# Moving the value products and what follows them one slot later in the first attention stage

**Profile.** The page is one execution under the profiler, slowest core; times in us unless marked ns, Lnnn a source line. Parts: engine busy times, 40 slices in busy tenths (PEclk is TensorE's granted clock), DMA queues, the critical chain, the costliest instruction groups (busy, mean ns, idle before and its releaser), DMA issues. The chain is left out here.

```text
span 1157.9 us, 18872 instructions
## 1 busy us (share of the span) xinstructions
PE 918.1 (79%) x5686; PEld 617.3 (53%) x5687; DVE 570.1 (49%) x1290; ACT 450.0 (39%) x879; POOL 383.3 (33%) x725
## 2 busy tenths in 40 slices
PE   6688866886799999926777649997999977877763
PEld 4455544775666666714444415664666655545541
DVE  4778854674432212237998532221111125777774
ACT  4355534652132223205666422221222213555654
POOL 5656642455300000046875302110000022566550
PEclk9899987997599999966899869998999986797895
DMA  5599103011111111128310030001111110000002
GB/s 173 166 371 385 44 1 123 10 47 46 54 43 59 58 61 56 55 75 317 129 33 7 1 109 30 25 18 60 46 45 45 36 48 10 15 15 15 2 1 73
DMA packets 72860, 84.16 MB, mean 73 GB/s; under 512 B 8299, under 2 KB 64595, under 8 KB 72787
## 3 DMA queue, kind: packets, MB, share of 16 engines
q1 hardware_dynamic: 68179, 70.65, 18.2%
q0 software_dynamic: 4608, 12.59, 3.3%
HBM read 45.73 MB, written 37.49 MB: 72 GB/s over the span
## 5 line engine op out<-in xcount | busy, mean ns | idle before, releaser
L1718 PE MATMUL PS<-WE,tmp 128*128 x496 | 184.3, 515 | 0.0
L1334 DVE TENSOR_TENSOR tmp<-PS,tmp 128x352 f32<-128x352 f32 (+1 forms) x78 | 47.4, 608 | 264.7 <-ACT tmp L898 264.7
L573 POOL TENSOR_TENSOR tmp<-tmp,small 128x616 f32<-128x616 f32 x96 | 116.7, 1216 | 103.2 <-DVE small L1025 102.6
L898 ACT ACTIVATE tmp<-PS 128x352 f32<-128x352 f32 (+1 forms) x78 | 41.4, 531 | 217.7 <-PE PS L1718 217.7
L788 ACT ACTIVATE tmp<-PS 128x768 f32<-128x768 f32 x96 | 77.9, 811 | 114.5 <-PE PS L1500 113.1
L1718 PEld LDWEIGHTS PS<-WE,tmp 128*128 128x128 f32 x496 | 90.7, 193 | 59.3 <-issue 34.7
L1498 PE MATMUL PS<-ident,tmp 128*128 128x128 f32 x384 | 67.8, 305 | 45.8 <-POOL rsx L560 25.8
L1738 PE MATMUL PS<-WE,tmp 128*128 (+1 forms) x418 | 101.0, 380 | 2.1 <-DVE tmp L1346 2.1
L538 POOL DMA_INDIRECT WE<-ys,slot_u x32 | 32.7, 1021 | 203.0 <-DMA ys<-tmp 193.4
L1413 PE MATMUL PS<-ident,XN 128*128 128x128 f32 x208 | 40.8, 330 | 69.3 <-ACT XN L724 69.3
L724 ACT ACTIVATE XN<-X,SHIFTS,RSTDS 128x256 f32<-128x256 f32 x104 | 56.4, 592 | 79.8 <-POOL SHIFTS L518 79.8
(11 more groups left out here) (254 smaller groups left out, 1652.9 us busy)
## 6 DMA issues: line engine op xcount, KB each, us to landing
xs_regions<-WE SPq DMA_DIRECT2D x11, 1536.0 KB, 13.5
ys<-tmp SPq DMA_DIRECT2D x62, 128.0 KB, 1.7
WE<-in_L_w SPq DMA_DIRECT2D x16, 352.0 KB
tmp<-xs_regions SPq DMA_DIRECT2D x39, 128.0 KB, 2.0
WE<-in_L_rgT SPq DMA_DIRECT2D x8, 512.0 KB
WE<-in_L_ruT SPq DMA_DIRECT2D x8, 512.0 KB
WE<-in_L_rdT SPq DMA_DIRECT2D x8, 512.0 KB
tmp<-xs SPq DMA_DIRECT2D x23, 128.0 KB, 2.0
```

The lines of the kernel that those rows point to most:

```text
L573: pool.tensor_tensor(sc, sc, spread(mx[:, q], SK), ALU.add).then_inc(shifted, 1)
L1334: dve.tensor_tensor(HH[:, q, 0:F], PS[:, 2 * q + 1, 0:F], SL[:, q, 0:F], ALU.mult).then_inc(hh_ready, 1)
L1718: last = pe.matmul(PS[:, 2 * q + k, 0:F], XS[:, q, c], w, start=c == 0, stop=c == G - 1)
```

**Timings so far.**

| what | value |
|---|---|
| median of three runs | 1160.98 us (1159.98 to 1161.36) |
| the profiled execution: time, span | 1159.67 us, 1157.9 us |
| busy over the span: TensorE, VectorE, ScalarE, GpSimd | 918.1, 570.1, 450.0, 383.3 us |
| 80 to 100 us, inside the first attention: TensorE, VectorE, ScalarE, GpSimd busy, of 20 us | 16.96, 15.72, 10.67, 13.22 us |
| granted TensorE clock, 60 to 160 us | 1.00 |
| granted TensorE clock, 160 to 180 us, its last slots and the start of the next stage | 0.59 |

**Computes.**

```python
def _L0_xattn_ref(query, key, value, mask, attn_bias, w_q, b_q, w_k, b_k, w_v, b_v, w_o, b_o):
    Q = proj(query, w_q, b_q, query.shape[1])
    K = proj(key, w_k, b_k, key.shape[1])
    V = proj(value, w_v, b_v, value.shape[1])
    scores = jnp.einsum('bhqd,bhkd->bhqk', Q, K) / math.sqrt(D_K)
    scores = scores + attn_bias[:, None, :, :]
    pad = mask[:, None, None, :] == 0
    scores = jnp.where(pad, jnp.float32(-1000000000.0), scores)
    attn = jax.nn.softmax(scores, axis=-1)
    out = jnp.einsum('bhqk,bhkd->bhqd', attn, V)
    out = out.transpose(0, 2, 1, 3).reshape(query.shape[0], query.shape[1], D_MODEL)
    return out @ w_o.T + b_o

x = x + _L0_xattn_ref(_layernorm(x, axis=-1), ctx_1024, ctx_1024, mask, bias, ...)
x = x + _L0_ffn_ref(_layernorm(x, axis=-1), ...)
```

**Patch.** For the first attention alone, value products, output scaling, output projection, residual add with its statistics, the norm's steps, the normalising and the transposes of the normed rows come one slot later; the stage has one slot more. The other two attentions have a delay of zero. Scores, maxima, exponentials, sums, transposes of the weights, queries and the residual bias stay in their slots. A `range` that ends one later and conditions on the slot less the delay do all of it.

```diff
@@ -249,6 +249,7 @@
         FED_FROM = dict(a2="e1", a3="e2")
         SUM = dict(a0=0, a2=8, a3=16)
         LAYER = dict(a0=0, a2=1, a3=2)
+        LATE = dict(a0=1, a2=0, a3=0)
 
 
         def queries_slot(b):
@@ -294,7 +295,7 @@
 
         def slots_of(stage):
 
-            return range(gather_slot(0, 0, 0, 1) if stage in FED_FROM else 0, transpose_slot(B - 1) + 1)
+            return range(gather_slot(0, 0, 0, 1) if stage in FED_FROM else 0, transpose_slot(B - 1) + LATE[stage] + 1)
 
         def norm_order(stage):
 
@@ -562,7 +563,7 @@
                         if stage in FED_FROM:
                             pool.wait_ge(xn_ready, norms + order["in", b] + 1)
                         pool.tensor_tensor(x_of(b), x_of(b), repeat(rows[:, 1], T), ALU.add).then_inc(out_bias, 1)
-                    bd = batch_at(deviations_slot, s)
+                    bd = batch_at(deviations_slot, s - LATE[stage])
                     if bd is not None:
                         i = order["out", bd]
                         deviations_and_shifts(norms + i, bd)
@@ -571,7 +572,7 @@
                         pool.wait_ge(max_ready, u + 1)
                         sc = SC[:, s % 4].rearrange("p (h k) -> p h k", k=SK)
                         pool.tensor_tensor(sc, sc, spread(mx[:, q], SK), ALU.add).then_inc(shifted, 1)
-                    bt = batch_at(transpose_slot, s)
+                    bt = batch_at(transpose_slot, s - LATE[stage])
                     if bt is not None and stage == "a3":
                         pool.wait_ge(xn_ready, norms + order["out", bt] + 1)
                         pool.tensor_tensor(x_of(bt), x_of(bt), repeat(rows[:, 1], T), ALU.add).then_inc(biased, 1)
@@ -786,7 +787,7 @@
                         act.wait_ge(pt_psum, u0 + u + 1)
                         after(act, ot_ready, (u0 + u) // 2 - 1 if u >= 4 else 0)
                         act.activation(PT[:, u % 4], PT_PSUM, ACT.Copy).then_inc(pt_ready, 1)
-                    bn = batch_at(deviations_slot, s)
+                    bn = batch_at(deviations_slot, s - LATE[stage])
                     if bn is not None:
                         i = order["out", bn]
                         after(act, xt_psum, norms + i)
@@ -1049,7 +1050,7 @@
                     if s == 0 and stage == "a3":
                         for i in range(B // 2):
                             value_blocks(2, i)
-                    b = batch_at(residual_slot, s)
+                    b = batch_at(residual_slot, s - LATE[stage])
                     if b is not None:
                         if stage != "a3":
                             dve.wait_ge(out_bias, B * layer + b + 1)
@@ -1058,15 +1059,15 @@
                         reciprocal_sums(s - 2)
                     if 0 <= s < NU:
                         biased_scores(s)
-                    if s % 2 == 0 and 4 <= s <= NU + 2:
-                        scaled_outputs((s - 4) // 2)
+                    if (s - LATE[stage]) % 2 == 0 and 4 <= s - LATE[stage] <= NU + 2:
+                        scaled_outputs((s - LATE[stage] - 4) // 2)
                     if b is not None:
                         row_stats(norms + order["out", b], b)
                     b = batch_at(add_slot, s)
                     if b is not None and stage in FED_FROM:
                         add_gathered(stage, b)
                         row_stats(norms + order["in", b], b)
-                    b = batch_at(transpose_slot, s)
+                    b = batch_at(transpose_slot, s - LATE[stage])
                     if b is not None and stage == "a3":
                         dve.wait_ge(xn_ready, norms + order["out", b] + 1)
                         dve.tensor_reduce(amax[:, b:b + 1], XN[:, :, :], AX.XY, ALU.max, apply_absolute_value=True).then_inc(amax_taken, 1)
@@ -1540,16 +1541,16 @@
                         scores(s)
                     if s == 3:
                         pe.wait_ge(blocks_ready, 4 * (layer + 1))
-                    if 3 <= s < NU + 3:
-                        values(s - 3)
+                    if 0 <= s - 3 - LATE[stage] < NU:
+                        values(s - 3 - LATE[stage])
                     bq = batch_at(queries_slot, s)
                     if bq is not None and bq > 0 and stage != "a2":
                         queries(bq)
-                    bo = batch_at(out_proj_slot, s)
+                    bo = batch_at(out_proj_slot, s - LATE[stage])
                     if bo is not None:
                         out_projection(bo)
-                    for slot_of, which in ((in_transpose_slot, "in"), (transpose_slot, "out")):
-                        bt = batch_at(slot_of, s)
+                    for slot_of, which, late in ((in_transpose_slot, "in", 0), (transpose_slot, "out", LATE[stage])):
+                        bt = batch_at(slot_of, s - late)
                         if bt is not None and (which, bt) in order:
                             bank_x_free()
                             sent["xt"] += 1
```

**Outcome.** The kernel needs nearly the same time, 0.41% less.

The changed kernel takes 1156.26 us (median of six; 1153.81 to 1156.74) against 1161.22 us of the kernel before beside it (1159.98 to 1162.38). The ratio is 0.9959, with a 95% interval of 0.9944 to 0.9973, so it is faster by 4.96 us, 0.4%. The profiled execution has a span of 1154.4 us, and the meeting of the engines behind the first attention comes some 5.5 us earlier: ScalarE's first instruction of the next stage starts at 172.14 us where it started at 177.65. The lines of the changed kernel stand one higher than before (L1512 is L1513, L952 is L953), and those of the kernels under Experiments by up to three more.

A forecast was written before the change was run, and what follows sets the result against it. VectorE, busy but for a 1.48 us stop per 14.5 us batch, was taken to bound the first attention. Gain of 8 to 9 us, less 2 us for neighbouring slots, drain even: net about 7 us, 1154 us (1149.5 to 1160).

The forecast's parts named there:

- The main cause: First attention: value products wait for ScalarE's copy of the transposed weights (13.3 us), delaying the projection behind VectorE's 1.48 us stop.
- one term: Value products on TensorE begin right after the output sums, some 1.2 us earlier; VectorE's stop shrinks to about 0.3 us.
- The cost put on the neighbouring slots: Projection beside next queries on TensorE, norm steps just before residual bias on GpSimd: 0.2 to 0.3 us a batch lost.
- The end of the stage: Drain of the first attention: about 0.8 us of value products moves behind the last transposes, two copy waits go; even.
- The other side: First attention: bunched steps delay row sums and max shifts 1.5 us a batch, drain 3.6 us; about 1166 us; slower 0.08.

**Why the prediction was right, and which terms were off.**

**The main cause was right.** In the kernel before, VectorE was busy nearly all through a batch of 14.50 us except for 1.48 us before its residual add, where it waited for the output projection. The projection was late because the value products ahead of it waited for ScalarE's 0.81 us copy of the transposed weights. One more slot between copy and value products took that wait from 13.3 to 0.2 us (in the stretch from 56 to 160 us), the stop from 1.48 to 0.71 us, and the batch from 14.50 to 13.71 us. Cutting the copy to 0.49 us in the kernel before, by copying half of the columns, with no slot moved, gave a batch of 13.81 us and the same time, 1156.19 us against the change's 1156.26; the same cut in the changed kernel gave nothing (1156.76 us).

**The gain was put too high at one term.** The forecast said that the output sums would be the next thing to hold the value products, so that TensorE could begin them at once after these sums, some 1.2 us earlier, and that the stop would fall to about 0.3 us. They begin 0.47 us after the sums end, 0.79 us earlier than before, and the stop is 0.71 us. Only one wait of the value products for the sums is on record from 56 to 160 us, of 0.3 us. What stands between are the scores of the same slot, ahead of the value products in TensorE's own order: it reaches them only when the sums are ending. Just before them it transposes the weights of two slots before, and these stand behind the transposes of the normed rows, which waited 0.79 us for the norm. With that wait taken out the stop was 0.56 us, and then the transposes of the weights waited 0.47 us for GpSimd's spread of the reciprocals, which stands behind a shift of 1.22 us. With 0.27 us of GpSimd's copying taken out as well the stop was 0.44 us. The forecast looked at what the value products themselves wait for, and not at when TensorE gets to them.

**The cost put on the neighbouring slots was not there.** The forecast took off 0.2 to 0.3 us a batch for projection and queries now being neighbours and for GpSimd's norm steps and bias coming close together. With queries and bias moved along, so that nothing of a batch had changed its order, the batch was 13.87 us, 0.16 us longer than with the change; with only that order changed in the kernel before it was 14.32 us, 0.18 us shorter than 14.50. So the 0.79 us of a batch are two parts: 14.50 - 13.87 = 0.63 us from the distance alone, and 0.16 us from the order. These 0.16 us are read from traces, one execution each, and no timed kernel shows them: moving queries and bias along made 1155.74 us, and the order alone 1163.23 us against 1161.25. Why the new order is a little quicker is not shown.

**The two misses pull opposite ways.** The distance alone gave 0.63 us a batch where 1.2 us were forecast, and the order gave 0.16 us where it was to cost 0.2 to 0.3 us. Net, 0.9 to 1.0 us a batch were forecast and 0.79 us measured. With 0.63 us and the cost as forecast, seven batches would have given some 3 us and not 5.5. So it is in part luck that the time came out only 2.3 us from the forecast of 1154 us.

**The end of the stage came out about even, as forecast.** From the last row maximum to the next stage it was 23.2 us before and 23.4 us after, though the stage has one slot more. Before, the value products waited three times 0.90 us for the copy in these last slots; after, once, for 0.19 us. So the last unit's value products began 8.6 us behind the last row maximum, where it was 9.7 us before.

**The sum.** The forecast put 1.2 us for seven to eight batches at 8 to 9 us, though the product is 8.4 to 9.6 us, and took off 2 us, for about 7 us. Measured, seven times 0.79 us are 5.5 us, and from the first row maximum of the stage to the last the changed kernel took 102.13 us (46.66 to 148.79) where it took 107.60 us before (46.88 to 154.48), 5.47 us less. With 0.22 us that were there at the first one and 0.2 us lost at the end, the next stage starts 5.5 us earlier. The timed kernels differ by 4.96 us. The other side, a kernel slower because the bunched steps cost 1.5 us a batch and the drain a whole slot, had neither of its conditions.

**What to carry to other kernels.**

In a software pipeline over several in-order engines, find the engine with the least slack and follow its one regular stop back: here a 0.43 us wait of TensorE in each slot was worth removing because it stood ahead of the projection that VectorE stopped for. When a consumer is moved a slot away from its producer, size the gain by when the engine arrives at the consumer, with all that stands ahead of it in its own order, and not by when the operand is ready; here the value products could start 0.8 us earlier and not 1.2 us. Shortening the suspected producer, in the kernel before and after, is a cheap test of such a reading, as no instruction changes its slot. And take batches of the same kind when you compare two traces: one pause of 0.54 us in place of 0.17 fell inside the first four batches of one kernel and outside those of the other, and would have hidden 0.1 us of the 0.79 in a mean over them.

**What was not expected of the hardware.**

The granted clock can hide or make a good part of a difference like this one. The changed kernel had a granted TensorE clock of 0.97 from 50 to 60 us, and its first residual add came at 70.45 us. Three kernels built on it, with the same work in the same slots at the start but for a shorter copy, a left-out wait or a left-out copy, had 0.72, 0.67 and 0.67, and their first residual adds came at 71.36, 72.31 and 72.33 us. These are one execution each, and no run shows why the clock differed.

The end of the program shows the same. The profiled pair differs by 5.5 us at the end of the first attention but only by 3.5 us in its spans. The changed kernel was still 5.8 us ahead at the last residual add but one of the third attention, and 3.6 us at the last one. Between these two adds both kernels do the same work in the same order, but the output projection ahead of the last add ran at full clock (2.4 GHz) in the kernel before and at half (1.2 GHz) in the changed one. These are its rows, before and after:

```profile
1127.69 1.97 PE L1435 MATMUL PS<-W,tmp 128*128 128x256 f32 x8 [0.78 <-ACT XT L731]
```

```profile
1122.59 3.52 PE L1436 MATMUL PS<-W,tmp 128*128 128x256 f32 x8 [0.78 <-ACT XT L732]
```

From the start of the last unit's value products to the end of this projection TensorE took 4.45 us before (1125.21 to 1129.66) and 6.58 us after (1119.53 to 1126.11), 2.1 us of the 2.3 us that were lost between the two adds. No run shows why the clock had fallen in one and not in the other.
